# Expert products of two more experts as 16-bit halves, gelu's table and the router's exponential moved, and a shorter lead of the first products

## The edit

Only one unit of expert 0 stays in 32 bits; the units 1 to 3 are made of 16-bit halves, so ScalarE casts and VectorE subtracts for four experts ahead of the layer and no longer for two. ScalarE takes one gelu of two columns after the first layers' routing. The exponential in the second router is a power of e on GpSimd. VectorE and ScalarE take the halves of the activations ahead of the routing. `h` runs two units ahead of `o`.

```diff
--- before.py
+++ after.py
@@ -12,7 +12,7 @@
 
 
 from contextlib import ExitStack
-from math import exp
+from math import e as BASE_OF_EXP, exp
 
 import numpy as np
 from concourse import mybir
@@ -108,7 +108,7 @@
 
 WHOLE_TURNS = ("f1", "a2", "a3")
 
-WHOLE_EXPERTS = 2
+WHOLE_EXPERTS, WHOLE_UNITS = 0, 1
 HU = 2
 NU = E * M1 // HU
 NH = 6
@@ -147,18 +147,19 @@
     o += [("gate_tanh", 0), ("rec", 0), ("piece", 1), ("piece", 2), ("piece", 3)] + both("weigh0")
     o += both("turn_w0") + both("gates0") + [("turn_c", 0), ("bias_low", 1), ("piece_low", 1)]
 
-    o += both("combine0") + [("norm", "f0"), ("piece", 4)] + [("w1", e) for e in (2, 3)] + [("piece_low", 2), ("norm_end", "f0"), ("piece_low", 3)] + turn("f0")
-    o += [("turn_c_low", 0), ("logits0", 0), ("base_x", 0), ("route", "0"), ("piece", 5), ("lora_scale", 0), ("piece_low", 4)] + both("lora") + both("base0")
+    o += both("combine0") + [("norm", "f0"), ("piece", 4)] + [("w1", e) for e in range(4)] + [("piece_low", 2), ("norm_end", "f0"), ("piece_low", 3)] + turn("f0")
+    o += [("turn_c_low", 0), ("logits0", 0), ("base_x", 0), ("route", "0"), ("piece", 5), ("lora_scale", 0), ("piece_low", 4)] + both("lora") + both("base0") + [("gelu_table", 0)]
 
     o += [("k", 0), ("k", 1)] + both("add_base0") + [("norm", "a1"), ("k", 2), ("norm_end", "a1")]
     o += [("norm", "f1"), ("k_low", 0), ("k", 3), ("norm_end", "f1"), ("v", 0)] + turn("f1")
-    o += [("k_low", 1), ("k_low", 2), ("logits1", 0), ("route", "1"), ("f1_halves", 0), ("h", 0), ("h", 1), ("h", 2), ("k_low", 3), ("v_low", 0), ("w1_low", 2), ("w1_low", 3), ("piece_low", 5)]
+    o += [("k_low", 1), ("k_low", 2), ("w1_low", 0), ("logits1", 0), ("f1_halves", 0), ("w1_low", 1), ("route", "1"), ("h", 0), ("h", 1)]
+    o += [("k_low", 3), ("w1_low", 2), ("v_low", 0), ("w1_low", 3), ("piece_low", 5)]
 
 
     fill = [range(6 + 2 * e, min(8 + 2 * e, len(PIECES))) for e in range(E)]
     early = (2, 2, 2, 2, 3, 3, 3, 0)
     for e in range(E):
-        o += [("h", u) for u in (2 * e + 3, 2 * e + 4) if u < NU] + [("o", e)] + [("w1", e + 4)] * (e + 4 < E) + [("piece", i) for i in fill[e]] + weight_ops(early[e])
+        o += [("h", u) for u in (2 * e + 2, 2 * e + 3) if u < NU] + [("o", e)] + [("w1", e + 4)] * (e + 4 < E) + [("piece", i) for i in fill[e]] + weight_ops(early[e])
         o += [("w1_low", e + 4)] * (e + 4 < E) + [("piece_low", i) for i in fill[e]] + ([("add_o", e - 1)] if e else []) + weight_ops(early[e] and 2)
 
     o += [("exp_table", 0), ("v", 1), ("v", 2), ("v", 3), ("k3", 0), ("v3", 0), ("add_o", E - 1)]
@@ -339,6 +340,7 @@
         STAGE = sb("weights_stage", [P, LOADED_COLS], F32)
         EXPERTS = sb("experts", [P, E * EXPERT_COLS], F32)
         HF = sb("hidden", [P, NH, HU * T], F32)
+        EULER = sb("base_of_exp", [P, TT], F32)
         W1H, W1L = (sb(n, [P, E - WHOLE_EXPERTS, I1], F16) for n in ("experts_in_hi", "experts_in_lo"))
         WH, WL = sb("weights_hi", [P, ALL_COLS], F16), sb("weights_lo", [P, ALL_COLS], F16)
         WD = sb("fp4_down", [P, K2 * D], F32)
@@ -522,6 +524,7 @@
                             pattern=[[-1, P]], channel_multiplier=1)
             g.memset(MHALF[:, :], -0.5)
             g.memset(PHALF[:, :], 0.5)
+            g.memset(EULER[:, :], BASE_OF_EXP)
             g.memset(FOUR[:, 0:1], 1.0)
             g.memset(FOUR[:, 1:2], 4.0)
             g.memset(ONES[:, :], 1.0)
@@ -543,6 +546,10 @@
                         g.tensor_tensor(HALVES[:, n[1], :], VAR2[:, n[1], :], MHALF[:, :], ALU.pow).then_inc(EV["rstd_ready"], 1)
                         continue
                     g.tensor_tensor(dst[:, :], var[:, :], MHALF[:, :], ALU.pow).then_inc(EV["rstd_ready"], 1)
+                if step == "route" and k == "1":
+
+                    pool.wait_ge(EV["route_diff"], 2)
+                    g.tensor_tensor(RT[:, 1, :], EULER[:, :], RT[:, 0, :], ALU.pow).then_inc(EV["route_exp"], 1)
                 if step == "square0" and k == 1:
                     pool.wait_ge(EV["square_eps"], 1)
                     g.tensor_tensor(SM[:, 1, :], SM[:, 2, :], PHALF[:, :], ALU.pow).then_inc(EV["square_root"], 1)
@@ -620,8 +627,8 @@
                     b = until_filled(act, "gates0", k)
                     a.activation(col(TMP, k), b[:, 0:D], ACT.Tanh)
                     a.activation(col(TMP2, k), b[:, D:2 * D], ACT.Tanh, scale=0.5).then_inc(EV["gates0_tanh"], 1)
-                if step == "route" and k != "3":
-                    act.wait_ge(EV["route_diff"], {"0": 1, "1": 2}[k])
+                if step == "route" and k == "0":
+                    act.wait_ge(EV["route_diff"], 1)
                     a.activation(RT[:, 1, :], RT[:, 0, :], ACT.Exp).then_inc(EV["route_exp"], 1)
                 if step == "gates3":
                     b = bank("logits3", 0)
@@ -658,6 +665,9 @@
                     a.copy(QTH[:, :], QTF[:, :]).then_inc(EV["f1_high"], 1)
                 if step == "q":
                     high(("q", k), Q2H[:, k, :], "q_high", n=2 * T, scale=SCALE2)
+                if step == "gelu_table":
+
+                    a.activation(SPARE[:, :], MHALF[:, :], ACT.Gelu)
                 if step == "exp_table":
 
                     act.wait_ge(EV["constants"], 2)
@@ -1316,7 +1326,7 @@
                     fill(z, "k", k)
                 if step == "h":
                     e = k * HU // M1
-                    if e < WHOLE_EXPERTS:
+                    if k < WHOLE_UNITS:
                         pe.wait_ge(experts_loaded[e], 16)
                     else:
                         pe.wait_ge(EV["f1_low"], 1)
```

## What the kernel has to compute

```python
# per core: one of 8 sequences, x and ctx of 256 tokens x 128 features, float32
x = x + tanh(g_xattn[0]) * L0_xattn(layernorm(x), ctx)     # attention with gates
x = x + tanh(g_ffn[0])   * L0_ffn(layernorm(x))            # LoRA experts, top 2 of 8
x = x + tanh(g_xattn[1]) * L1_xattn(layernorm(x), ctx, ctx) # recurrence, decay 0.9
x = x + tanh(g_ffn[1])   * L1_ffn(layernorm(x))            # the stage of the change
x = x + tanh(g_xattn[2]) * L2_xattn(layernorm(x), ctx)     # 16 heads of 64
x = x + tanh(g_ffn[2])   * L2_ffn(layernorm(x))            # FP4-quantized, 352 hidden
x = x + tanh(g_xattn[3]) * L3_xattn(layernorm(x), ctx)
x = x + tanh(g_ffn[3])   * L3_ffn(layernorm(x))            # 8 experts of 64, and a shared one

# L1_ffn: 8 experts, 128 -> 512 -> 128, gates of the top 2
logits = xt @ Wg.T
topk_logits, topk_idx = jax.lax.top_k(logits, 2)
w = jax.nn.softmax(topk_logits, axis=-1)
gates = zeros.at[rows, topk_idx].add(w)
h = jax.nn.gelu(jnp.einsum('th,ehi->tei', xt, W1) + b1, approximate=False)
o = jnp.einsum('tei,eih->teh', h, W2) + b2
y = jnp.einsum('te,teh->th', gates, o)
```

## The kernel as it stood

| | |
|---|---|
| measured time | 139.03 us (138.71 to 139.40, 3 runs) |
| profiled execution | 138.91 us, span of the slowest core 137.1 us |
| granted TensorE clock | full in every slice |
| busy over the span: PE, DVE, ACT, POOL | 102.4, 104.9, 75.5, 12.0 us |
| 33 to 38 us (5.00): PE, DVE, ACT busy | 4.15, 3.83, 3.81 us |
| 38 to 40 us (2.00): PE, DVE, ACT busy | 1.78, 2.00, 2.00 us |
| 40 to 45 us (5.00): PE, DVE, ACT busy | 5.00, 3.94, 4.94 us |
| 45 to 63 us (18.00): PE, DVE, ACT busy | 18.00, 14.57, 10.30 us |

### Profiler output for the unedited kernel

One profiled execution on the slowest core, in us unless ns is written; L12 is line 12 of the kernel. 1 busy time (PEld: TensorE's weight loads), 2 busy tenths in 40 slices (PEclk: granted clock), 3 DMA queues, 4 the chain that ended last, 5 costly groups with the idle time before them and its releaser, 6 DMA issues.

```text
span 137.1 us, 2752 instructions; the slowest of 8 cores (135.4 to 137.1 us)
## 1 busy us (share of the span) xinstructions
PE 102.4 (75%) x977; PEld 76.5 (56%) x977; DVE 104.9 (76%) x338; ACT 75.5 (55%) x174; POOL 12.0 (9%) x37
## 2 busy tenths in 40 slices
PE   0155833598989999999687667957878568788993
PEld 0133522375779999996455556947725226354472
DVE  4658698888697769984847898797896996767971
ACT  3369482326699864463667969775324222334630
POOL 5232003022000000000100000000040000403000
PEclk9999999999999999999999999999999999999999
DMA  6899999993000000000000000000000000000001
GB/s 102 200 277 288 324 330 334 354 337 128 0 0 0 0 5 0 0 0 7 0 0 0 5 0 5 0 0 5 0 0 2 0 5 2 0 0 0 0 5 38
DMA packets 3281, 9.44 MB, mean 69 GB/s; under 512 B 500, under 2 KB 1268, under 8 KB 3268
## 3 DMA queue, kind: packets, MB, share of 16 engines
q1 hardware_dynamic: 3268, 9.26, 22.1%
HBM read 9.13 MB, written 0.13 MB: 68 GB/s over the span
## 4 chain that ended last, share of the span: by engine, by line
PE 40%; DVE 35%; ACT 12%; issue 7%; DMA 2%; POOL 1%; SPq 0%; DVEq 0%; ACTq 0%
PE bank L1339 11%; PE bank L1189 5%; PE bank L1203 5%; PE bank L1191 4%; PE bank L1190 4%; DVE experts L1076 4%; ACT experts L670 3%; DMA ctx_turned<-ctx_turned_dram 2%; PE bank L1349 2%; ACT experts L677 2%; DVE stats L758 2%; POOL rstd L545 1%; DVE experts L1082 1%; PE bank L1365 1%; DVE weights_lo L903 1%
## 5 line engine op out<-in xcount | busy, mean ns | idle before, releaser
L1339 PE MATMUL bank<-experts,hidden 128*128 128x128 f32 x128 | 16.4, 279 | 0.0
L650 ACT ACTIVATE hidden<-bank,vectors 128x256 f32<-128x256 f32 x32 | 12.5, 482 | 6.3 <-PE bank L1191 6.2
L1339 PEld LDWEIGHTS bank<-experts,hidden 128*128 128x128 f32 x128 | 15.6, 192 | 0.2
L1203 PE MATMUL bank<-identity,normed 128*128 128x128 f32 x14 | 4.1, 351 | 12.5 <-DVE normed L893 10.3
L1213 PE MATMUL bank<-zeros 128*128 128x512 f16 x49 | 12.2, 379 | 1.8 <-DVE fp_hidden L1115 1.6
L1203 PEld LDWEIGHTS bank<-identity,normed 128*128 128x128 f32 x14 | 2.1, 151 | 15.2 <-issue 5.8
L1076 DVE TENSOR_TENSOR experts<-experts 128x1024 f16<-128x1024 f32 (+1 forms) x9 | 9.9, 1104 | 0.9 <-ACT experts L677 0.9
L1378 PE MATMUL bank<-values_one_hi,experts 128*128 128x65 f16 x64 | 6.6, 194 | 4.3 <-DVE experts L1082 4.3
L670 ACT ACTIVATE experts<-bank 128x512 f32<-128x512 f32 x16 | 8.7, 600 | 1.0 <-PE bank L1365 1.0
L543 POOL TENSOR_TENSOR tail_rstd<-tail_var_eps,minus_half 128x2 f32<-128x2 f32 x6 | 4.1, 698 | 55.7 <-DVE tail_var_eps L859 55.7
L1365 PE MATMUL bank<-hidden,keysT_hi 64*128 64x128 f16 x128 | 6.8, 217 | 2.7 <-DVE hidden L746 2.1
(11 more groups left out here) (290 smaller groups left out, 311.8 us busy)
## 6 DMA issues: line engine op xcount, KB each, us to landing
experts<-experts_dram SPq DMA_DIRECT2D x8, 512.0 KB, 12.4
weights_stage<-weights_dram SPq DMA_DIRECT2D x3, 512.0 KB, 7.4
weights_stage<-weights_dram SPq DMA_DIRECT2D x1, 832.0 KB, 19.1
weights_stage<-weights_dram SPq DMA_DIRECT2D x1, 640.0 KB, 18.0
fp_weight_rows<-fp_rows_dram SPq DMA_DIRECT2D x1, 576.0 KB, 16.4
weights_stage<-weights_dram SPq DMA_DIRECT2D x1, 424.0 KB, 4.5
weights_stage<-weights_dram SPq DMA_DIRECT2D x1, 196.0 KB, 17.0
bias_rows<-bias_rows_dram SPq DMA_DIRECT2D x1, 131.2 KB
```

Source lines behind the costliest of these rows:

```text
L650: z = a.activation(HF[:, k % NH, i * T:(i + 1) * T], b[:, i * T:(i + 1) * T], ACT.Gelu, bias=VEC[:, m:m + 1], scale=1.0)
L1203: i = nc.tensor.transpose(b[0:rows, n * P:(n + 1) * P], src, IDENT[:, :])
L1339: mm(col(b, j), HF[:, u, h:h + P], w2(k, m), start=m == 0, stop=False)
```

## Measured

Run time went up by 1.3%.

The changed kernel takes 140.79 us (median of 6 runs, 140.08 to 141.85), against 139.11 us before in the same runs. The ratio is 1.0127, with a 95% interval of 1.0083 to 1.017. The change makes the kernel slower by 1.3%, about 1.7 us.

The account below looks back on a forecast made before the run. The expert stage was taken as waiting for VectorE's bank releases up to 40 us, then TensorE-bound to 63 us. A left-over unit of 0.65 us, less slack, made 139.03 + 0.62 = 139.65 us, range 138.9 to 140.4.

Parts of the forecast that it names:

- VectorE's queue decides, and the cheaper products of units 1 and 2 gain nothing: Up to 40 us VectorE releases banks; units 1 and 2 lie ahead of a wait, only unit 3's 0.5 us can count.
- the sum: Whole kernel: 139.03 + 0.62 us, the lower end of 0.65 to 0.7 us less a little for slack, gives 139.65 us.
- the other way that was named: Ahead of unit 3: VectorE's halves clear about 1.3 us sooner, product savings stay, near 138.2 us; chance of over 0.5% faster 0.13.
- Expert 0's second product starts as before, with four units done instead of five: Mixture-of-experts stage: it starts near 40.0 us, before 39.97, after the values' half ends near 39.9, with four units done.
- A unit of 0.65 us is left over for the stretch that TensorE bounds: From about 38 to 63 us: the fifth unit adds its full time, so the stage ends 0.65 to 0.7 us later.
- GpSimd's power delays the end of the routing: Routing starts near 36.1 instead of 35.22 us, meets a 0.7 us power instead of a short exponential, ends near 38.1.
- The table load and ScalarE's exponential were off the path, and four casts fit into its idle time: Ahead of unit 3: it waited for VectorE's last key half, not gelu; the four early casts fit ScalarE's idle time.
- The shift of the schedule is the whole price: After the mixture-of-experts stage: it ends 0.65 to 0.7 us later and the rest shifts with it; 0.62 us was summed.

## Looking back

### Why the prediction was wrong

The main cause: making experts 0 and 1 of 16-bit halves puts two subtractions (0.60 us each from start to start) into VectorE's queue ahead of the two halves that release TensorE's banks. The saving on TensorE turned into waits of 1.2 to 1.6 us and 0.4 us, and in 5 of 6 runs TensorE's clock fell on one to three of the eight cores. With the long wait filled with useless products the loss was 0.85 us, the price of the late schedule; the other 0.8 to 0.9 us is the clock's. With experts 0 and 1 back in 32 bits (without their casts and subtractions), and all else of the change kept, the kernel took 138.84 us against 138.70 us before (ratio 1.0013). With all of the change kept, and only the two releasing halves moved ahead of the routing, it took 137.62 us (ratio 0.9932).

What was forecast was slower by 0.62 us, 139.65 us in a range of 138.9 to 140.4. Measured were 140.79 us and a ratio of 1.0127. Point by point:

- **VectorE's queue decides, and the cheaper products of units 1 and 2 gain nothing.** Right: the wait ahead of unit 3 went from 0.3 us to 1.2 to 1.6 us. Moving the releasing halves forward, with no work taken away, made the kernel 1.9% faster than the changed one by the two ratios. The price of the products was misread: a 32-bit unit was put at 1.15 us (38.17 to 39.32) and its saving at 0.5 us. But three such units take 2.84 us in one row before, and one takes 0.95 us unbroken in the changed kernel (34.56 to 35.51), so the saving is 0.3 us a unit at most. The 1.15 us hold about 0.2 us in which no matmul started: the next unit needs VectorE's half of expert 2, and starts 0.1 us after its end. This price did not enter the sum, only the other way that was named, 138.2 us if VectorE's halves come 1.3 us sooner. With the releasing halves first the ratio of 0.9932 gives 138.2 us against the 139.11 us of this measurement: the mechanism holds there, and the exact agreement is partly luck.
- **Expert 0's second product starts as before, with four units done instead of five.** Right within 0.1 us on cores like the one that set the time before. There the key products pass from a start every 0.21 us to one every 0.11 us only at their end, and this second product begins 12.2 us after the first key product (before: 12.2 on cores 2 and 6; after: 12.2 on cores 1 and 3; forecast: 12.3). The forecast was made from one such core, and took it for all. On the six others the kernel before reached it after 11.4 us on the mean, and the changed one needs 11.76 us on its six others, because VectorE's queue levels them out. The mean over cores is 0.28 us later.
- **A unit of 0.65 us is left over for the stretch that TensorE bounds.** Right in size: from the first of these second products to the end of the last it takes 23.77 us instead of 23.04, 0.73 us more. By itself the lead is harmless: with three units ahead again the ratio stays at 1.0136.
- **GpSimd's power delays the end of the routing.** Wrong, and small. The power took 0.69 us, but VectorE had 0.72 us of the routing's own work to do meanwhile and waited for none of it: the routing took 1.89 us (35.56 to 37.45) against 1.86 us before (35.22 to 37.08).
- **The table load and ScalarE's exponential were off the path, and four casts fit into its idle time.** Right as far as was tried: with the table load and the exponential moved and the 32-bit products back the time is that of before. The four casts stayed when the releasing halves went first, and the first key product, behind them, started at 27.5 us on the mean there, 27.6 us in the changed kernel and 27.6 us before.
- **The shift of the schedule is the whole price.** This is the step that failed. The sum put nothing down for the clock: it took TensorE's full speed behind the wait for granted. In the profiled run core 4 waited 1.62 us, and from 39.8 to 43.2 us its granted clock was 0.50, that is 1.2 GHz instead of 2.4. From the first second product to the end of the last took 25.40 us there instead of 23.77, and the core was the slowest. In 5 of the 6 runs the slowest core had a mean clock near 0.988, and the run in which none had it was the fastest (140.08 us). With TensorE kept busy in the same wait by six products of zeros, nothing else changed, no core fell, and the kernel took 139.56 us, ratio 1.0061. That is 0.85 us over before, close to the 0.62 us of the sum. The missing term is the rest, 0.8 us by the times and 0.9 us by the ratios.

The Trainium skill, page "TensorE: Matmul & The Clock Gate", Part 1, says that a monitor of TensorE's activity passes either half or all of the clock's pulses, and that half is the default that activity lifts. The trace agrees: 0.50 behind the wait, 1.00 ahead of it and again from 43.2 us on. The same part says that the monitor's phase is not tied to the kernel, so that one program differs between runs. The runs agree, as far as they differ: it was core 4 in one run and core 6 in the next, while other cores with equally long waits (1.62 us on core 2, 1.63 us on core 6 of the first) kept the full clock.

### What to carry to other kernels

Ahead of a stretch that one engine bounds, list what the helping engine does in order, and let what releases banks go first; work that is only needed later, such as a routing, goes behind it. Cheaper matmuls that lie ahead of such a wait gain nothing, and the helper work that they cost can make it longer. A wait of TensorE like this one, 1.2 to 1.6 us and then 0.4 us more, is to be priced as its length plus a chance of half clock behind it (8 of 48 cores here), and with eight cores and the slowest counted, a small chance per core becomes nearly the rule (5 of 6 runs). What a product costs is read from a stretch in which it follows its like without a break, not from its start to that of the next kind.

### What the hardware showed that was not expected

- In the one trace that shows it, the clock fell behind a wait of 1.62 us, 0.8 us of work, another wait of 0.38 us and 0.5 us of work. The mean clock of 0.987 or 0.988 that this leaves was seen on 8 of the 48 cores in the changed kernel's 6 runs, and on 5 of 40 with the lead of three. It was seen on none of 40 with the first wait filled to 0.4 us or less, on none of 80 with the 32-bit products back, and on none of 40 with the releasing halves first. So the second wait alone did not bring it; what else of the pattern is needed was not tried.
- The column of the granted clock did not tell all. In the kernel before it says 1.00 for core 2 from 28 to 33 us, while 256-column products of 16-bit data start every 0.21 us there and every 0.11 us from 39 us on. So the granted clock before was not full throughout. Some cores of the runs have a mean clock of about 0.95, and it tells of this same stretch. On 5 of the 48 profiled cores of these six kernels the column says 0.50 for 13.65 us from 18 or 19 us on, and these are just the five whose matmuls near 16 to 17 us start every 0.11 us. On the 43 others they start every 0.21 us there, with the column at 1.00. In these traces a slow stretch thus stands in the column only where it began from the full clock, and the pace of the matmuls tells the rest. A mean of 0.95 marks no slower core: by kernel, the spans with it lie from 0.3 us above to 0.3 us below those with 1.00, on the mean. Such cores occur in all six kernels' runs. When the pace doubles differs from core to core by about 1 us (the first expert product starts 6.3 to 7.3 us after the first key product), before and after. What sets that moment is open.
- VectorE has a pause of 0.40 us in which it waits for nothing that the profile shows. In the kernel before, and with the 32-bit products back, both with 338 instructions on VectorE, it lies at the end of the expert layer. In the four kernels with 340 instructions it has moved to the first addition after the quantized layer's down product. The chain of the changed kernel, core 7, there:

```profile
114.48 0.02 DVEq L484
114.50 0.40 issue
114.91 0.36 DVE x L1133
```

Before, the same step had 0.06 us. It cancels in the end time (from the end of the last second product to the end of the span all cores need about 74.1 us before and after), but a reading of either stretch alone would find about 0.35 us won or lost. That it goes with the place in VectorE's program is a guess from these two positions; its cause stays open.
